# Weaving the down-projections of the experts and the next element's row maxima into the up-projections

### What is the reference?

```
x = LN(x + L0_attn(x))   # 16 query heads, 4 key/value heads of 8, causal, inner layer norm, bias
x = LN(x + L0_ffn(x))    # 4 usable experts of 704 hidden, top 2 gated; silu(x@w1) * (x@w3) @ w2
x = LN(x + L1_attn(x))   # one head of 64, causal
x = LN(x + L1_ffn(x))    # 128 -> 512 -> 128; h + phase * w * sin(theta + 0.1 h), relu
```

```
attn_logits = einsum('bghnd,bmhd->bghnm', q, k);  attn_logits = where(causal, attn_logits, -1e10)
attn = softmax(attn_logits);  out = einsum('bghnm,bmhd->bghnd', attn, v)
```

### Which lines change?

In each of the 22 up-projection steps TensorE now does w1, then w3, then the down-projection of the step before it, and in steps 5 to 18 also up to three (five in step 7) groups of the next element's scores for maxima. A group is one bank, not a pair: 44 reductions per element in place of 22. The w3 products and the score groups share a ring of three banks in one order. The down-projections of an expert are gathered over all four token tiles in one bank, two banks taking turns, and `mix` of an expert runs within steps 7, 12 and 18 and after the last. The transposition of the maxima comes after step 21, followed by one last down-projection. On ScalarE the copy of the transposed maxima comes behind the load of the Exp table. The stacks of q are filled in four blocks of four heads, and the score groups go by these blocks. The second feed-forward's stages are moved by a few steps.

```diff
+TILE_HEADS = ((0, 4), (1, 2), (2, 1), (3, 1))
+HEADS = 4
+LATER_GROUPS = [(qt, h0, hn) for c0 in range(0, NH, HEADS) for qt, hn in TILE_HEADS for h0 in range(c0, c0 + HEADS, hn)]
+W1_BANKS = (0, 5)
+RING_BANKS = (1, 2, 3)
+Y_BANKS = (7, 4)
+MAX_PLACES = {s: (1, 1, 1) for s in range(5, NM)}
+MAX_PLACES[7] = (4, 0, 1)
+SIN_AT, ACTIVATE_AT, RECTIFY_AT, OUTPUT_AT, OUT_AT = 6, 8, 9, 10, 14
+MIX_AT = (7, 12, 18)
...
+            def ring_bank(b, more, event):
+                bank, before_it = RING[more][event]
+                if isinstance(before_it, int):
+                    if more:
+                        pe.wait_ge(dve_part, 3 * b + 4 + before_it)
+                elif before_it[0] == "hid":
+                    pe.wait_ge(dve_hid, NM * b + before_it[1] + 1)
+                else:
+                    pe.wait_ge(dve_max, NG * (b + 1) + before_it[1] + 1)
+                return bank
...
+            def experts_down(b, s):
+                pe.wait_ge(dve_hid, NM * b + s + 1)
...
+                for e, j, m in DOWN_PARTS[s]:
+                    if e >= 2 and j == FULL:
+                        pe.wait_ge(dve_mix, E * b + e - 1)
+                    for t in range(NT):
+                        last = mm(ps[:, Y_BANKS[e % 2], cols(t)], hidT[:, m, cols(t)],
+                                  down[:, e * (FULL + 1) + j, :], start=(j == FULL and t == 0),
+                                  stop=(j == FULL - 1), skip_group_check=True)
+                last.then_inc(pe_down, 1)
...
-                    for j in range(NG):
-                        scores_for_max(b, j)
-                        if j < DOWN_EARLY:
-                            experts_down(prev, j)
-                    transpose_max(b)
-                    for n in range(DOWN_EARLY, DOWN_PIECES):
-                        experts_down(prev, n)
...
+                for s in range(NM):
+                    experts_up1(b, s, back)
+                    for place in range(3):
+                        if place == 1:
+                            experts_up3(b, s, more)
+                        if place == 2:
+                            if s == 1:
+                                gate(b)
+                            if s:
+                                experts_down(b, s - 1)
+                        if more:
+                            for j in PLACES[s, place]:
+                                scores_for_max(b + 1, j)
...
+                if more:
+                    transpose_max(b + 1)
+                experts_down(b, NM - 1)
...
                 load_table(ACT.Exp, 1)
+                if more:
+                    max_rows(b + 1)
```

More of the change, by code:

```diff
@@ L65 @@
 TWO_ONES = float(np.frombuffer(np.uint32(0x3F803F80).tobytes(), np.float32)[0])
-MAX_GROUPS = [(qt, h0, hn) for qt, hn in ((0, 4), (1, 2), (2, 1), (3, 1)) for h0 in range(0, NH, 2 * hn)]
-TILE_GROUPS = [[j for j, (qt, _, _) in enumerate(MAX_GROUPS) if qt == t] for t in range(NT)]
+TILE_HEADS = ((0, 4), (1, 2), (2, 1), (3, 1))
+FIRST_GROUPS = [(qt, h0, hn) for qt, hn in TILE_HEADS for h0 in range(0, NH, hn)]
+TILE_GROUPS = [[j for j, (qt, _, _) in enumerate(FIRST_GROUPS) if qt == t] for t in range(NT)]
+HEADS = 4
+LATER_GROUPS = [(qt, h0, hn) for c0 in range(0, NH, HEADS) for qt, hn in TILE_HEADS for h0 in range(c0, c0 + HEADS, hn)]
+NG = len(FIRST_GROUPS)
+HEAD_GROUPS = NG * HEADS // NH
 UNITS = [(t, kb, pair) for t in range(NT) for kb in [t] + list(range(t)) for pair in range(H // 2)]
@@ L92, with ring @@
 SIN_STACK, ROW_STACK, HI_STACK = 3, 5, (5, 5, 5, 6)
[L94 to L99, removed]
+ORDER = [m for c in range(2) for m in [E * FULL + c] + list(range(2 * FULL * c, 2 * FULL * (c + 1)))]
+W1_BANKS = (0, 5)
+RING_BANKS = (1, 2, 3)
+Y_BANKS = (7, 4)
+X_BANK = 6
+MAX_PLACES = {s: (1, 1, 1) for s in range(5, NM)}
+MAX_PLACES[7] = (4, 0, 1)
+PLACES = {}
+for s in range(NM):
+    for place in range(3):
+        done = sum(len(v) for v in PLACES.values())
+        PLACES[s, place] = list(range(done, min(NG, done + MAX_PLACES.get(s, (0, 0, 0))[place])))
+LAST_PLACE = max(k for k, v in PLACES.items() if v)
+def ring(more):
+    events = []
+    for s in range(NM):
+        for place in range(3):
+            if place == 1:
+                events.append(("hid", s))
+            if more:
+                events += [("max", j) for j in PLACES[s, place]]
+    n = len(RING_BANKS)
+    return {ev: (RING_BANKS[k % n], events[k - n] if k >= n else k) for k, ev in enumerate(events)}
+RING = {more: ring(more) for more in (False, True)}
 GROUPS1 = [(0, 2), (2, 1), (3, 1)]
 NB1 = len(GROUPS1)
-EXPERT_TILES = [[FULL * e + j for j in range(FULL)] + [E * FULL + e // 2] for e in range(E)]
+DOWN_PARTS = [[] for _ in range(NM + 1)]
+for s, m in enumerate(ORDER):
+    if m < E * FULL:
+        DOWN_PARTS[s].append((m // FULL, m % FULL, m))
+    else:
+        for i in range(2):
+            DOWN_PARTS[s + i].append((2 * (m - E * FULL) + i, FULL, m))
+LAST_DOWN = [max(s for s in range(NM) if any(p[0] == e for p in DOWN_PARTS[s])) for e in range(E)]
 W_TURNS = 10
@@ L108 @@
 N_HOLD = 60
-N_FRONT = 26
-N_BACK = 24
+N_FRONT = 23
+N_BACK = 17
 X1, S1, T1, V1, A1 = (6, 8, 10), (11, 12, 19), (15, 16), (17, 18), (13, 14)
@@ L303, in build @@
         qk_out = sem("qk_out")
-        qk_in = sem("qk_in")
+        k_in = sem("k_in")
+        q_in = [sem(f"q_in{c}") for c in range(NH // HEADS)]
         m_in = sem("m_in")
@@ L399, in bank1, with hidden_bank @@
             return (5, 6, 0 if final(b) else 5)[n]
+        def hidden_bank(b, f):
+            return 5 + f % 2 if final(b) else X_BANK
         def first(b):
@@ L436, in restack @@
                 sp.wait_ge(qk_out, 16 * 2 * PARTS * b)
[L438 to L444, removed]
+                for c in range(NH // HEADS):
+                    heads = slice(HEADS * c, HEADS * (c + 1))
+                    for k in range(PARTS):
+                        sp.dma_start(qstack[PARTS * HD * k:PARTS * HD * (k + 1), heads, :]
+                                     .rearrange("p h n -> p (h n)"),
+                                     q_rows[:, HEADS * S * c:HEADS * S * (c + 1)]).then_inc(q_in[c], 16)
+                    if c == 0:
+                        for k in range(PARTS):
+                            for a in range(PARTS):
+                                r0 = HD * (PARTS * k + a)
+                                sp.dma_start(kstack[r0:r0 + HD], k_scr[k]).then_inc(k_in, 16)
             def restack_max(b):
@@ L694, in gate_tanh, with silus @@
                 sc.activation(lgx[:, 3], lgx[:, 2], ACT.Tanh).then_inc(act_gate, 1)
[L696 to L700, removed]
+            def silus(b, s):
+                act.wait_ge(pe_up, 2 * NM * b + 2 * s + 1)
+                if not (first(b) and s < 3):
+                    act.wait_ge(dve_hid, NM * b + s - 2)
+                sc.activation(silu[:, s % 3, :], ps[:, W1_BANKS[s % 2], :], ACT.Silu).then_inc(act_silu, 1)
             def qk1_out(b):
@@ L817, in element @@
                 x1T_out(b, 1)
[L818 to L822, removed]
+                for s in range(NM):
+                    if more and s in (1, 2):
+                        act.wait_ge(dve_qk, 2 * b + 2 + s)
+                    silus(b, s)
+                    if back and s == 0:
                         x3_out(prev)
-                    if back and 1 <= m < 1 + NF:
-                        hidden1_out(prev, m - 1)
-                    if back and m == SIN_AT:
+                    if back and 1 <= s < 1 + NF:
+                        hidden1_out(prev, s - 1)
+                    if back and s == SIN_AT:
                         for f in range(NF):
                             sines(prev, f)
-                    if back and SIN_AT + 3 <= m < SIN_AT + 3 + NF:
-                        rectify(prev, m - SIN_AT - 3)
-                    if m == 6:
+                    if back and RECTIFY_AT <= s < RECTIFY_AT + NF:
+                        rectify(prev, s - RECTIFY_AT)
+                    if s == 5:
                         gate_tanh(b)
                 load_table(ACT.Exp, 1)
+                if more:
+                    max_rows(b + 1)
             element(0, True, False)
@@ L894, in scores_for_max @@
             def scores_for_max(b, j):
[L895 to L910, removed]
@@ L911, in scores_for_max @@
-                last.then_inc(pe_max, 1)
+                if first(b):
+                    (qt, h0, hn), bank = FIRST_GROUPS[j], j % 4
+                    if j >= 4:
+                        pe.wait_ge(dve_max, j - 3)
+                else:
+                    qt, h0, hn = LATER_GROUPS[j]
+                    bank = ring_bank(b - 1, True, ("max", j))
+                    if j == 0:
+                        pe.wait_ge(k_in, 16 * TERMS * b)
+                    if j % HEAD_GROUPS == 0:
+                        pe.wait_ge(q_in[j // HEAD_GROUPS], 16 * PARTS * b)
@@ new lines, in scores_for_max @@
+                n = (qt + 1) * P
```

(194 more changed lines are left out.)

40 lines of the change are left out of this document (18 added, 22 removed).

### What did one profiled run look like?

The page is one execution under the profiler, slowest core; times in us unless marked ns, Lnnn a source line. Parts: engine busy times, 40 slices in busy tenths (PEclk is TensorE's granted clock), DMA queues, the critical chain, the costliest instruction groups (busy, mean ns, idle before and its releaser), DMA issues.

```text
span 557.4 us, 9100 instructions
## 1 busy us (share of the span) xinstructions
PE 500.1 (90%) x3369; PEld 369.5 (66%) x3369; DVE 362.0 (65%) x875; ACT 245.7 (44%) x382; POOL 80.3 (14%) x106
## 2 busy tenths in 40 slices
PE   7868898999899889989899989999899899999874
PEld 5653336889764468869754468878744578898763
DVE  5398746558855667578855668589647658515564
ACT  4663574440048648520058548420077457300352
POOL 7081231000003120000013120000023010000010
PEclk9997999999999989999999989999899899999997
DMA  4720001400000023010000041000000000000000
GB/s 114 248 66 2 2 1 53 108 2 1 1 5 1 2 66 77 1 39 0 4 0 1 0 96 45 0 19 1 5 2 0 1 1 1 1 19 1 2 1 20
DMA packets 13248, 14.06 MB, mean 25 GB/s; under 512 B 2466, under 2 KB 12137, under 8 KB 12993
## 3 DMA queue, kind: packets, MB, share of 16 engines
q1 hardware_dynamic: 12664, 10.68, 7.8%
q0 software_dynamic: 544, 2.88, 1.4%
HBM read 10.84 MB, written 2.52 MB: 24 GB/s over the span
## 4 chain that ended last, share of the span: by engine, by line
PE 55%; issue 20%; DVE 15%; ACT 5%; POOL 3%; POOLq 0%; DVEq 0%; ACTq 0%
PE ps L1073 15%; PE ps L1007 6%; DVE negmax L1380 5%; PE ps L909 5%; PE ps L981 4%; PE ps L863 4%; PE ps L865 3%; PE ps L864 3%; ACT hidT L669 3%; PE ps L905 2%; POOL ln_s L564 2%; PE ps L1131 2%; PE ps L1090 1%; DVE nparts L1391 1%; PE ps L980 1%
## 5 line engine op out<-in xcount | busy, mean ns | idle before, releaser
L1380 DVE TENSOR_REDUCE negmax<-ps 128x2 f32<-128x768 f32 (+3 forms) x88 | 97.4, 1125 | 20.8 <-PE ps L909 17.7
L669 ACT ACTIVATE hidT<-ps 128x1024 f32<-128x1024 f32 x80 | 78.9, 1029 | 58.0 <-PE ps L981 57.6
L1073 PE MATMUL ps<-down,hidT 128*128 128x128 f32 x768 | 99.0, 279 | 1.6 <-DVE hidT L1488 1.6
L1073 PEld LDWEIGHTS ps<-down,hidT 128*128 128x128 f32 x768 | 95.6, 195 | 3.2 <-DVE hidT L1488 2.0
L1488 DVE TENSOR_TENSOR hidT<-silu,ps 128x512 f32<-128x512 f32 x88 | 59.5, 685 | 43.5 <-ACT silu L700 24.2
L564 POOL TENSOR_TENSOR ln_s<-ln_s,power 128x1 f32<-128x1 f32 (+2 forms) x36 | 26.8, 744 | 398.6 <-DVE ln_s L1327 321.3
L700 ACT ACTIVATE silu<-ps 128x512 f32<-128x512 f32 x88 | 52.0, 597 | 48.4 <-PE ps L865 48.3
L863 PE MATMUL ps<-x_hi,up_hi 128*128 128x512 f32 x176 | 71.7, 408 | 0.0
L865 PE MATMUL ps<-x_hi,up_lo 128*128 128x512 f32 x176 | 69.8, 397 | 0.0
L864 PE MATMUL ps<-x_lo,up_hi 128*128 128x512 f32 x176 | 69.6, 395 | 0.0
L909 PE MATMUL ps<-kstack,qstack 96*128 96x128 bf16 (+3 forms) x256 | 57.3, 305 | 0.0
(11 more groups left out here) (202 smaller groups left out, 734.9 us busy)
## 6 DMA issues: line engine op xcount, KB each, us to landing
qstack<-q_scr SPq DMA_DIRECT2D x9, 384.0 KB
hidT<-in_L_ffn_w POOLq DMA_DIRECT2D x2, 1408.0 KB, 11.0
down<-in_L_ffn_w SPq DMA_DIRECT2D x4, 320.0 KB, 3.5
q_scr<-qparts SPq DMA_DIRECT2D x9, 128.0 KB
xin<-in_L_attn_x SPq DMA_DIRECT2D x4, 256.0 KB, 3.5
out<-y SPq DMA_DIRECT2D x4, 256.0 KB, 2.3
kstack<-k_scr SPq DMA_DIRECT2D x27, 32.0 KB
f<-in_L_ffn_W SPq DMA_DIRECT2D x2, 256.0 KB, 8.2
```

The costliest lines, as they stand in the source:

```text
L669: sc.activation(probs[:, slot(n), :].rearrange("p (a n) -> p a n", a=2), ps[:, pair:pair + 2, :], ACT.Exp, scale=SCALE0).then_inc(act_exp, 1)
L1073: last = mm(ps[:, DOWN_BANKS[t], cols(e)], hidT[:, EXPERT_TILES[e][j], cols(t)], down[:, e * (FULL + 1) + j, :], start=(e == 0 and j == 0) ...
L1380: ve.tensor_reduce(negmax[:, qt, h0:h0 + 2 * hn].rearrange("p (a h) -> p a h", a=2), ps[:, pair:pair + 2, 0:hn * n].rearrange("p a (h n) - ...
```

### How fast was the old version?

| what | value |
|---|---|
| median of 3 executions | 560.83 us |
| profiled execution: time / span | 559.16 / 557.4 us |
| TensorE busy | 500.1 us (90%) |
| VectorE busy | 362.0 us (65%) |
| ScalarE busy | 245.7 us (44%) |
| GpSimd busy | 80.3 us (14%) |
| mean granted TensorE clock | 0.975 |
| one load of a ScalarE function table | 1.28 us |
| last element's down-projections, alone on TensorE | about 490 to 510.3 us |

### Did it help?

Run time went up by 1.6%.

The kernel after takes 569.0 us (median of four executions, 568.43 to 572.41), against 560.87 us before: 1.0159 times, with a 95% interval of 1.0108 to 1.0209. It is 8.1 us slower, where 565 us was forecast, within 553 to 575.

The account below looks back on a forecast made before the run. TensorE was taken to set the time, with only its idle time able to move. Sum: 560.8 - 11 + 10 + 6 + 2, damped for overlapping stalls to about 565 us, 8 in 10 between 553 and 575.

Parts of the forecast that it names:

- about 3.5 us idle at each of three hand-overs, 10 us: Hand-over of the maxima into the stack: 5.5 us from last up-projection, TensorE fills 2, about 3.5 us idle, three times.
- The chain: After the last up-projection: 1.5 us to the table load's end, 0.6 for the copy, 3.4 for three DMAs, 5.5 in all.
- 2 to 4 us of stalls in each of the two middle elements: Steps 5 to 18: VectorE some 47 us against TensorE's 46, in order over three banks; stalls of 6 us together.
- the same matmuls before and after, so only its idle time can move: Where the change acts TensorE sets the time, with unchanged matmuls, so only its idle time can change.
- 11 us of idle time: Gain: about 9 us of waits in the stages of maxima, about 2 more where down-projections fill early steps.
- The tail: End of the kernel: 1 us lost, since last product, mix and statistics are no longer staged by tile.
- The first element's maxima: Start of the kernel: about 1 us more at the maxima of the first element.
- +10, +6 and +2: Losses: 10 us at hand-overs, 6 of stalls in the middle elements, 2 for first element's maxima and tail.
- The sign: Whole kernel: slower after the change, chance 0.54, against 0.33 for faster and 0.13 for within 0.3%.
- the damping by 3: In the sum: the total was reduced to about 565 us because part of the stalls overlap the hand-over.

### Why was the prediction right: the maxima reach the stack uncovered?

**The main cause.** The change makes the kernel 8.1 us slower because the transposition of the next element's maxima stands behind the last up-projection with 1.16 us of down-projection behind it, where 7.4 us stood before. TensorE then waits 3.4 to 3.8 us for the DMA that puts the maxima into the stack of queries, three times (10.9 us in the waits), and starts the exact scores at half clock. With the transposition and its copy alone moved two steps forward, and everything woven as it was, the kernel took 556.4 us, 12.6 less than the 569.0 of the change and 0.6% less than the 560.9 before. The converse holds too: in the kernel before, with nothing woven, the transposition alone moved behind all down-projections gave 568.7 us; by the profile 6.8 us of that lie in the three elements with a hand-over, 3.1 us in the start, which the move does not touch.

**The step "about 3.5 us idle at each of three hand-overs, 10 us" held, but was only two thirds of it.** The idle time is 3.4 to 3.8 us. Against the same kernel with the transposition moved two steps forward, a hand-over costs 4.35, 5.50 and 5.51 us, 15.4 in all. The prediction left out what follows the wait: the first matmuls of 512 columns start 0.43 us apart and not 0.22, at 1.2 and not 2.4 GHz, and the stage's granted clock is 0.96 where it was 1.00. With 24 useless matmuls in the wait (2.84 us) the scores of the first hand-over began at 163.5 us, without them at 163.8, but they ran at full clock, and the kernel took 565.95 us, 3.05 less than the change. The Trainium skill says in "TensorE: Matmul & The Clock Gate", section "What's actually happening", that "the default state is throttled, and activity releases the throttle"; this pair of runs agrees: the idle wait is followed by the lower clock, the filled one is not.

**The chain was counted rightly, but the table load costs next to nothing.** The prediction counted 5.5 us from the last up-projection to the landing. The chain of waits of the kernel with the change has it link by link (start, length, what):

```profile
158.05 1.28 ACT L680
...
159.46 0.58 ACT mparts L701
160.04 0.02 issue
160.05 0.58 SPq L500
160.63 0.05 issue
160.69 0.57 SPq L500
161.26 0.05 issue
161.31 2.19 DMA qstack<-mparts
163.49 0.27 issue
163.77 0.53 PE ps L1042
```

From 158.03, when the last silu ends, it is 5.7 us to the first exact score. The load of the Exp table stands in the chain, but the copy starts only 0.15 us behind the end of the transposition (159.30 us), which itself stands behind a down-projection; putting the copy ahead of the load could have gained no more than that, by this trace. What matters is where TensorE's transposition stands. Of the three DMAs two are issued before the last, 0.6 us each, and the last lands 2.19 us after its issue. The Trainium skill gives a fixed cost of about 2.0 us for a DMA in "DMA: Bandwidth & Descriptors", section "Anatomy of one DMA — SWDGE (gpsimd) path"; that is for DMAs from GpSimd and this one is SyncE's, but the trace is near that figure.

**The step "2 to 4 us of stalls in each of the two middle elements" was near, a little high.** The doubled reductions cost VectorE 9.6 us in all four elements (107.0 against 97.4 us busy), 2.4 each where 2 were counted. TensorE waited for them 1.8 and 1.9 us in the two middle elements and 0.9 in the first one's woven stage, against 1.2 us in one of them before. The three banks that products and scores share were nearly enough.

**The step that failed: "the same matmuls before and after, so only its idle time can move".** The prediction took 11 us of idle time off and put 6 us of stalls back, a net gain of 5. ScalarE's four loads of the Silu table cut the run into stretches, three of them with one hand-over each. With the transposition moved two steps forward, so that the hand-over is covered again, TensorE's idle time over these three is indeed 6.6 us less than before (16.8 against 23.4 us). But they are only 1.5 us shorter, because TensorE is busy 5.2 us longer (338.4 against 333.2 us) with as many matmuls and at the same granted clock in each stretch. What makes this is open. Matmuls of different kinds now alternate more often, and short waits may hide in the busy time, since the ends of matmuls are modelled; no run tells the two apart.

**The tail had the wrong sign, in part by luck.** 1 us of loss was forecast; from ScalarE's fourth load of the Silu table to the end the change is 5.0 us faster (115.09 against 120.09 us). 2.6 of them are the weaving: before, TensorE waited 1.6 us for the last product before the first down-projection and 0.87 us before the second feed-forward's first hidden tile. Woven, both are covered: from the first up-projection to the end of the last down-projection it is 59.95 us (461.95 to 521.90) against 62.53 (447.81 to 510.34). The rest is the clock. Ahead of this stretch 0.96 us went because eight matmuls took 1.06 us and not the 1.92 of half clock; with the transposition moved two steps forward they took 1.91 again. Behind it the last 32 matmuls took 4.07 us and 5.69 before, with a mean granted clock of 0.70 over them. From the end of the down-projections to these 32 the change is 0.2 us slower (34.34 against 34.16 us): so little is seen of the loss that was forecast for no longer working by tile. The first element's maxima cost 1.2 us, with 1 forecast.

**The sum.** Forecast: -11 of waits, +10, +6 and +2, which is +7, damped to +4 because stalls were to overlap the hand-over. Found in the profiled executions: -1.5 for the woven middle, +15.4 for the hand-overs, +1.2 at the first element, -5.0 at the end, which is +10.1, the difference of the spans (567.5 and 557.4 us). The sign and the main term were right. In the size errors cancel: the hand-overs cost 5.4 us more than forecast, the middle gained 3.5 less, and the damping by 3 is not found; against them the end came out 6 us better, 2.6 by its clock. That 565 lies within 4 us of the 569.0 measured is in part luck.

### What carries over to other kernels?

Before work is moved away from behind an instruction, ask what latency it was hiding there. Here the last 11 pieces of down-projection looked like a serial stage, but they covered a path of TensorE, ScalarE and DMA of about 4.9 us. When work is woven elsewhere, move the start of such a path forward to where its input is ready (it was ready 4.8 us earlier), and count a wait of TensorE together with the slow matmuls behind it. Do not take the busy time as fixed when matmuls of several kinds are mixed: here TensorE was busy 5.2 us longer with the same ones over three elements, for a reason that is open.

### What was not expected of the hardware?

- The length of a wait alone does not tell whether half clock follows. A wait of 3.4 us at the first hand-over was followed by scores at half clock, some seven of them. In the kernel before, 2.38 us ahead of the transposition were not (granted clock 1.00 in that stage), while 2.29 us at the same place of the third element were (0.96, the slow stretch from 395.3 us on). And 2.41 us ahead of the last element's up-projections were followed by half clock in the kernel before and in the changed one with the transposition moved two steps forward, but not in the changed one as it was.
- Useless matmuls of 128 columns, 24 in 2.84 us, were enough to hold the clock over the wait, even where 1.78 us of wait were left behind them (at the second hand-over).
- A load of ScalarE's function table took 1.28 us, and the next activation began 0.01 us after it (158.05, 159.34 us).
